# Pair-interaction sums on Trainium2: some groups folded by accumulating DMAs, halved groups summed two in one round

**Profile.** The page is one execution under the profiler, slowest core; times in us unless marked ns, Lnnn a source line. Parts: engine busy times, 40 slices in busy tenths (PEclk is TensorE's granted clock), DMA queues, the critical chain, the costliest instruction groups (busy, mean ns, idle before and its releaser), DMA issues.

```text
span 607.4 us, 22199 instructions
## 1 busy us (share of the span) xinstructions
PE 597.1 (98%) x10576; PEld 287.4 (47%) x10576; DVE 568.6 (94%) x496; ACT 16.2 (3%) x25; POOL 503.1 (83%) x114
## 2 busy tenths in 40 slices
PE   6999999999999999999999999999999999999997
PEld 1344444455455454445545545444445545444551
DVE  4999999999999999999999999999999899999982
ACT  0001000000000000000000000000000000000001
POOL 1979699889995979979999569996999677999680
PEclk9999999999999999999999999999999999999999
DMA  8994600163206150044310633006340245000000
GB/s 336 419 417 171 244 2 2 53 262 107 71 20 218 38 217 2 3 168 173 103 49 19 228 114 132 2 2 244 112 134 21 63 166 175 2 2 3 3 2 36
DMA packets 13482, 68.89 MB, mean 113 GB/s; under 512 B 1616, under 2 KB 1744, under 8 KB 11344
## 3 DMA queue, kind: packets, MB, share of 16 engines
q1 hardware_dynamic: 10368, 56.63, 25.8%
q10 hardware_dynamic: 3024, 10.84, 4.5%
HBM read 65.37 MB, written 2.10 MB: 111 GB/s over the span
## 4 chain that ended last, share of the span: by engine, by line
PE 98%; DMA 1%; ACT 1%; issue 0%; ACTq 0%
PE terms L247 78%; PE sums L277 16%; PE y_ps L315 4%; DMA k_sb<-in_k 1%; PE terms L344 0%; ACT L419 0%; ACT pair_sums L419 0%; PE y_ps L344 0%; ACT y_sb L423 0%; ACT products L423 0%; ACTq L425 0%; ACTq L422 0%; ACTq L418 0%
## 5 line engine op out<-in xcount | busy, mean ns | idle before, releaser
L247 PE MATMUL terms<-x_sb,k_sb 64*32 64x512 f32 x7936 | 588.0, 594 | 5.6 <-DMA k_sb<-in_k 5.4
L408 POOL TENSOR_TENSOR folds<-products 128x2048 f32<-128x2048 f32 x110 | 502.9, 4596 | 87.6 <-DVE products L398 86.8
L398 DVE TENSOR_TENSOR products<-terms,quad_x 128x1024 f32<-128x1024 f32 x448 | 514.5, 1215 | 26.2 <-PE terms L247 25.3
L247 PEld LDWEIGHTS terms<-x_sb,k_sb 64*32 64x32 f32 x7936 | 211.8, 106 | 234.0 <-issue 82.2
L277 PE MATMUL sums<-folds,sel_sb 64*32 64x512 f32 x1752 | 227.4, 589 | 0.5 <-ACT pair_sums L419 0.5
L277 PEld LDWEIGHTS sums<-folds,sel_sb 64*32 64x32 f32 x1752 | 55.9, 107 | 55.4 <-issue 29.8
L398 DVE TENSOR_TENSOR products<-terms,inner_x 128x1024 f32<-128x1024 f32 x48 | 55.5, 1217 | 1.6 <-PE terms L247 1.6
L315 PE MATMUL y_ps<-pair_sums,wt_sb 64*32 64x512 f32 x432 | 56.1, 589 | 0.0
L277 PE MATMUL sums<-products,sel_sb 64*32 64x512 f32 (+1 forms) x416 | 51.3, 589 | 0.0
L419 ACT COPY pair_sums<-sums 128x512 f32<-128x512 f32 x16 | 9.4, 586 | 451.9 <-PE sums L277 451.9
L277 PEld LDWEIGHTS sums<-products,sel_sb 64*32 64x32 f32 (+1 forms) x416 | 13.5, 107 | 12.4 <-issue 5.1
(11 more groups left out here) (1 smaller groups left out, 0.1 us busy)
## 6 DMA issues: line engine op xcount, KB each, us to landing
inner_x<-in_x_in SPq DMA_DIRECT2D x12, 2048.0 KB, 9.0
x_sb<-in_x SPq DMA_DIRECT2D x32, 512.0 KB, 9.2
quad_x<-in_x_quads SPq DMA_DIRECT2D x28, 512.0 KB, 4.0
k_sb<-in_k ACTq DMA_DIRECT2D x1, 1792.0 KB, 37.1
out_y<-y_sb ACTq DMA_DIRECT2D x7, 256.0 KB, 3.2
k_sb<-in_k ACTq DMA_DIRECT2D x1, 1536.0 KB, 30.7
k_sb<-in_k ACTq DMA_DIRECT2D x1, 1280.0 KB, 26.2
k_sb<-in_k ACTq DMA_DIRECT2D x4, 256.0 KB, 18.3
```

The lines of the kernel that those rows point to most:

```text
L247: mm = pe.matmul(terms[n % TERM_RING][32 * q:32 * q + 32, h, :], k_sb[64 * h:64 * h + 64, at + 32 * q:at + 32 * q + 32], x_sb[64 * h:64 * ...
L398: nc.vector.tensor_tensor(products[:, (G * t + g) % PRODUCT_RING, i], terms[n % TERM_RING][:, :, :], xi, ALU.mult).then_inc(products_ready, 1)
L408: nc.gpsimd.tensor_tensor(folds[:, f % FOLD_RING], z[:, :, 0, :], z[:, :, 1, :], ALU.add).then_inc(folds_ready, 1)
```

**Starting point.**

- time, median of 3: 608.92 us
- profiled execution, its own time: 609.27 us
- its span in the trace: 607.4 us
- TensorE busy: 597.1 us (98%)
- VectorE busy: 568.6 us (94%)
- GpSimd busy: 503.1 us (83%)
- ScalarE busy: 16.2 us (3%)
- DMA, mean over the span: 113 GB/s
- granted TensorE clock: 1.0 of full speed throughout

**Reference program.**

```python
NUM_FIELDS, EMB_DIM, D1 = 32, 64, 256          # 496 pairs i < j; batch 2048; everything float32
rows, cols = np.triu_indices(num_fields, k=1)
p = feat_emb[:, rows, :]
q = feat_emb[:, cols, :]
pij = jnp.einsum('bpe,dpe,bpd->bp', p, kernel, q)
return pij @ W.T + b
```

**Change tried.**

`products` and `folds` are replaced by `firsts` (7 slots) and `seconds` (3 slots): VectorE writes the even units of a group into one and the odd units into the other, and the fold is done in place, `firsts += seconds`. Four quad groups of each tile (2, 15, 21, 28; in the last tile three) are folded by a DMA that accumulates into SBUF, 128 partitions of 8 KB, and no longer by GpSimd. In twelve other groups (six pairs) GpSimd folds as before and then starts an accumulating DMA that adds 64 partitions of the folded group to the other 64; the two groups of a pair keep opposite halves, and one round, one half for each group, sums both. For this the order of the embedding dimensions on the partitions is changed (`stationary`, `x_quads`, `selectors`). GpSimd's queue issues these DMAs, at most 4 under way. Where each round rides is planned by `plan()`, at most one beside each pair of units. In the last tile the three first rounds of the second half of y move from the tail into the loop, and the last part of y is summed by VectorE. `POOL_UNITS` is empty, so that the code for it does nothing.

```diff
-PRODUCT_RING = 3
-FOLD_RING = 4
+FIRST_RING = 7
+SECOND_RING = 3
+DMA_RING = 4
...
-VISITS = {g + (2 if kind == "in" else 4 if g + 1 in IN_GROUP else 3): g for g, (kind, a, u) in enumerate(GROUPS)}
-VISITS = dict(sorted(VISITS.items()))
-
-Y_AT = {27: (0, 0), 28: (0, 1), 29: (0, 2), 34: (0, 3), 35: (1, 0), 36: (1, 1), 37: (1, 2), 38: (1, 3)}
+DMA_GROUPS = (2, 15, 21, 28)
+HALVED = ((0, 1), (4, 5), (8, 9), (13, 14), (18, 19), (25, 26))
+POOL_UNITS = ()
+
+LAG = {"pool": 6, "in": 3, "dma": 8, "halved": 8}
 LAST_UNFOLDED = (29, 30)
+HALF_OF = {g: h for pair in HALVED for h, g in enumerate(pair)}
...
+def plan():
+
+    due = []
+    for g, (kind, _, _) in enumerate(GROUPS):
+        if kind == "in":
+            due += [(2 * g + LAG["in"], ("sum", g, 0)), (2 * g + LAG["in"], ("sum", g, 1))]
+        elif g in HALF_OF:
+            if HALF_OF[g]:
+                due.append((2 * g + LAG["halved"], ("halved", *next(pair for pair in HALVED if g in pair))))
+        else:
+            due.append((2 * g + LAG["dma" if g in DMA_GROUPS else "pool"], ("sum", g, 0)))
+    slots, taken, last, groups, ends = {}, set(), 0, [], []
+
+    def put(at, item):
+        while at % (2 * G) in taken:
+            at += 1
+        taken.add(at % (2 * G))
+        slots[at] = item
+        return at
+
+    for at, item in sorted(due):
+        if item[0] == "halved" or item[2] == 0:
+            if groups and len(groups) % BANK_GROUPS == 0:
+                ends.append(last)
+                last += 1
+            groups += item[1:] if item[0] == "halved" else item[1:2]
+        last = put(max(at, last + 1), item)
+    ends.append(last)
+    at = 0
+    for o, k in [(0, 0), (0, 1), (0, 2), (0, 3), (1, 0), (1, 1), (1, 2), (1, 3)]:
+        at = put(max(at + 2, ends[k] + 2), ("y", o, k))
+    return dict(sorted(slots.items())), groups, ends
+
+
+SLOTS, SUM_ORDER, BANK_ENDS = plan()
+Y_ENDS = [max(at for at, item in SLOTS.items() if item[:2] == ("y", o)) for o in range(2)]
+
+LAST_Y = {57: 0, 58: 1, 59: 2}
+
+
+def tail(t, g):
+
+    return t == TILES - 1 and all(at >= 2 * G for at, item in SLOTS.items() if item[0] != "y" and g in item[1:3 if item[0] == "halved" else 2])
+
+
+def how_folded(t, g):
+    if GROUPS[g][0] == "in" or t == TILES - 1 and g in LAST_UNFOLDED:
+        return None
+    return "dma" if g in DMA_GROUPS and not tail(t, g) else "pool"
+
+
+def halved(t, g):
+    return g in HALF_OF and not tail(t, g)
+
+
+def by_pool(g, i):
+    return (g, i) in POOL_UNITS
+
+
+POOL_FOLDS = [(t, g) for t in range(TILES) for g in range(G) if how_folded(t, g) == "pool"]
+DMA_ADDS = [(t, g) for t in range(TILES) for g in range(G) if how_folded(t, g) == "dma" or halved(t, g)]
 
 
 def summed(t, g):
 
+    if g in HALF_OF:
+        g = next(pair for pair in HALVED if g in pair)[1]
     return G * t + SUM_ORDER.index(g) + 1
...
@@ -92,7 +160,8 @@
 def selectors():
     sel = np.zeros((128, 3, SEL_WIDTH), np.float32)
     for t in range(4):
-        sel[32 * t:32 * t + 32, 0, 28 + t] = 1
+        for h in range(2):
+            sel[64 * h + 16 * t:64 * h + 16 * t + 16, 0, 28 + t] = 1
...
                 w = 4 * a + 2 * pr + h
-                cols = [kernel[:, pair_index(4 * u + t, w), 32 * c:32 * c + 32] for t in range(4)]
+                cols = [kernel[:, pair_index(4 * u + t, w), 32 * c + 16 * b:32 * c + 16 * b + 16] for b in range(2) for t in range(4)]
...
-        products = sb("products", [128, PRODUCT_RING, GROUP, 2, COLS])
-        folds = sb("folds", [128, FOLD_RING, 2, 2 * COLS])
+        firsts = sb("firsts", [128, FIRST_RING, 2, 2 * COLS])
+        seconds = sb("seconds", [128, SECOND_RING, 2, 2 * COLS])
...
+        def wait_second_added(eng, t, g):
+
+            if how_folded(t, g) == "pool":
+                eng.wait_ge(folds_ready, POOL_FOLDS.index((t, g)) + 1)
+            else:
+                wait_dma_add(eng, t, g)
+
+        def home(t, g, i):
+
+            at = G * t + g
+            return (firsts[:, at % FIRST_RING], seconds[:, at % SECOND_RING])[i % 2][:, i // 2, :]
+
+        def wait_home(eng, t, g, i):
+
+            before = G * t + g - (FIRST_RING, SECOND_RING)[i % 2]
+            if before >= 0:
+                if i % 2 and how_folded(*divmod(before, G)):
+                    wait_second_added(eng, *divmod(before, G))
+                else:
+                    eng.wait_ge(groups_summed, summed(*divmod(before, G)))
+
...
+            def halved_sums(t, pair, h, second):
+
+                nonlocal rounds
+                if second:
+                    pe.wait_ge(sums_half_done, rounds)
+                else:
+                    wait_bank(t, pair[0])
+                wait_dma_add(pe, t, pair[h])
+                s = SUM_ORDER.index(pair[0])
+                mm = sum_rows(t, pair[h], 0, slice(64 * h, 64 * h + 64), 64 * h, False) if second or s % BANK_GROUPS \
+                    else first_rows(t, pair[h], h)
+                if second:
+                    mm.then_inc(groups_summed, 2)
+                else:
+                    mm.then_inc(sums_half_done, 1)
+                    rounds += 1
+
+            def first_rows(t, g, h):
+
+                r = 4 * (SUM_ORDER.index(g) % BANK_GROUPS)
+                for q in range(4):
+                    mm = pe.matmul(sums[32 * q:32 * q + 32, :], sel_sb[64 * h:64 * h + 64, 0, 28 - r:60 - r],
+                                   home(t, g, q // 2 * 2)[64 * h:64 * h + 64, COLS * (q % 2):COLS * (q % 2) + COLS],
+                                   start=True, stop=False, tile_position=(64 * h, 32 * q), skip_group_check=True)
+                return mm
...
+            def last_part(o):
 
                 for q in range(4):
-                    mm = pe.matmul(to[32 * q:32 * q + 32], wt_sb[:, k, 128 * o + 32 * q:128 * o + 32 * q + 32],
-                                   pair_sums[:, k, :], start=k == 0, stop=False, tile_position=(0, 32 * q),
+                    mm = pe.matmul(last_y[o][32 * q:32 * q + 32], wt_sb[:, BANKS - 1, 128 * o + 32 * q:128 * o + 32 * q + 32],
+                                   pair_sums[:, BANKS - 1, :], start=True, stop=False, tile_position=(0, 32 * q),
                                    skip_group_check=True)
-                return mm
+                mm.then_inc(last_y_ready, 1)
...
-                        two_units(t, g, 0, None, 0)
-                    else:
-                        two_units(t, g, 0, partial(half_sums, *which, 0), rounds % 2)
-                    if which[0] >= 0 and which[1] is not None and not folded(*which):
-                        two_units(t, g, 2, partial(half_sums, *which, 1), rounds % 2)
-                    elif part[0] >= 0 and len(part) == 3:
-                        two_units(t, g, 2, partial(half_y, *part), parts % 2)
-                    else:
-                        two_units(t, g, 2, None, 0)
+                    for i in (0, 2):
+                        at = 2 * g + i // 2
+                        of, item = (t, SLOTS[at]) if at in SLOTS else (t - 1, SLOTS.get(at + 2 * G))
+                        if t == TILES - 1 and at in LAST_Y:
+                            of, item = t, ("y", 1, LAST_Y[at])
+                        if (t, at) == (0, min(SLOTS)):
+                            pe.wait_ge(consts_landed, 32)
+                        if of < 0 or item is None:
+                            two_units(t, g, i, None, 0)
+                        elif item[0] == "sum":
+                            two_units(t, g, i, partial(half_sums, of, *item[1:]), rounds % 2)
+                        elif item[0] == "halved":
+                            two_units(t, g, i, partial(halved_sums, of, item[1:]), rounds % 2)
+                        else:
+                            two_units(t, g, i, partial(half_y, of, *item[1:]), parts % 2)
 
             last = TILES - 1
-            last_y = (y_ps[:, :], terms[(N * TILES - 3) % TERM_RING][:, 0, :])
-            sum_group(last, 28)
-            pe.wait_ge(products_ready, N * TILES - 2)
-            for k in range(BANKS - 1):
-                y_part(1, k, last_y[1])
-            sum_group(last, 29)
-            sum_group(last, 30)
+            for g in SUM_ORDER:
+                if tail(last, g):
+                    sum_group(last, g)
             pe.wait_ge(sums_saved, BANKS * TILES)
-            for o in range(2):
-                y_part(o, BANKS - 1, last_y[o]).then_inc(y_ready, 1)
+            pe.wait_ge(y_saved, 2 * TILES)
+            last_part(0)
+            last_part(1)
 
...
         @block.vector
         def _(dve):
             for t in range(TILES):
-                for g, (kind, a, u) in enumerate(GROUPS):
-                    if kind == "quad" and a == u + 1:
-                        dve.wait_ge(quad_landed[u], 16 * (t + 1))
-                    if kind == "in":
-                        dve.wait_ge(in_landed, 16 * (3 * t + a + 1))
-                    before = G * t + g - PRODUCT_RING
-                    if before >= 0:
```

(209 more changed lines are left out.)

36 lines of the change are left out of this document (19 added, 17 removed).

**Estimate beforehand.** TensorE and VectorE were taken to bind together, with floors of 586.0 and 585 us; some 3 us of waiting made a span of about 589, and 1.5 to 2 us beside it the predicted 590.5 us, range 586 to 603.

**After the run.** The edit cost 9.6% of the run time.

The changed kernel takes 666.66 us (664.35 to 673.31) against 609.12 us of the kernel before: a ratio of 1.096, 95% interval 1.088 to 1.104. The profiled execution has a span of 665.4 us, 58.0 us more than before.

A forecast was written before the change was run, and what follows sets the result against it.

The forecast's parts named there:

- 24 rounds go, worth 21.4 us of TensorE's path: TensorE from 20 to 590 us: 24 rounds of 16 matmul records removed at 0.89 us each, span 607.4 to 586.0 us.
- about 17 us that could be won: Middle of the run: of the 19 us that VectorE waits there, about 17 us can be won.
- VectorE's floor: VectorE over the whole span: 496 products make 568 us, plus 8.3 and 10.9 us, less about 2.7: 585 us.
- Some 3 us of waiting stay where the two floors meet: TensorE at 586.0 us and VectorE at 585 don't meet evenly: some 3 us of waiting stay, span about 589 us.
- The tail loses 2.7 us: Between VectorE's last product and the end: three rounds of y leave the tail, about 2.7 us less of 10.9.
- A few adds late by a microsecond or two: Adds meeting 2 MB loads: a few may miss the 9.5 us deadline by a microsecond or two; raises the range's upper end.
- GpSimd can pay for 63 issues up to 1.1 us each: GpSimd loses 15 folds, 69 us, and gets 63 DMA issues: no more to do if each costs 1.1 us or less.
- The strongest way to the other side, 0.45 us for each add, 618 us: Accumulating DMAs much slower than loads, or several GpSimd microseconds each: pipeline stands 28 us over 63 adds; slower had 0.12.
- A chance of 0.12: Whole kernel: the chance given to a slower result, beside 0.84 for faster and 0.04 for same.

**Why the prediction was wrong.**

**Main cause of the measured outcome.** The accumulating DMAs land too late for the buffers and for the fixed order of TensorE. With all 63 left out the kernel took 610.8 us in place of 666.7: 55.9 of the 57.5 us lost. The remaining 1.6 us is what the rest of the change does to the kernel before. The 55.9 us hold both the stalls and the lower clock that follows some of them (last section). Two things make the adds late, and each was changed by itself:

*An add behind another add in the same queue.* The chain of waits of the changed kernel from 252 us on, at group 15, which is folded by DMA right behind the halved groups 13 and 14:

```profile
252.82 4.84 POOL firsts L579
...
257.96 0.63 POOL firsts L560
258.59 11.13 DMA firsts<-seconds
...
269.75 1.24 DVE seconds L545
```

and VectorE in the timeline of that time:

```profile
265.73 1.22 DVE L545 TENSOR_TENSOR firsts<-terms,quad_x 128x1024 f32<-128x1024 f32 x1
269.75 1.23 DVE L545 TENSOR_TENSOR seconds<-terms,quad_x 128x1024 f32<-128x1024 f32 x1 [2.81 <-DMA firsts<-seconds]
```

GpSimd issues the halved add at 257.96 and the add of 1 MB 0.63 us later. The second lands 11.1 us after its issue; the adds of group 21, with no other right ahead of them, land in 7.0 to 7.5 us. VectorE wanted the slot of `seconds` at 266.95, 8.4 us after the issue, so an add alone would have been in time. Groups 2 and 15 did this in all four tiles, the eight direct waits of 32.3 us; VectorE never waited directly for groups 21 and 28. With the two moved one group on, the direct waits were 3.3 us. The longest of the eight, 11.1 us in tile 0, has the weights' loads as a second reason: that add landed 22.8 us after its issue, and with no group halved it still took 15.1 us there and VectorE waited 5.3. The Trainium skill, "DMA: Bandwidth & Descriptors", section "Two DMAs through the same engine are not ordered", says that within one queue of one DMA engine descriptors start in order but are pipelined. By that the second add starts moving only behind the first; the 11.1 us, beside 7.0 to 7.5 for an add alone, agree.

*An add beside loads.* The halved add of group 5 starts with the 3 MB of loads that follow group 6. The view of DMA issues for 364 to 374 us of the changed kernel:

```profile
inner_x<-in_x_in SPq DMA_DIRECT2D x1, 2048.0 KB, 12.9
x_sb<-in_x SPq DMA_DIRECT2D x2, 512.0 KB, 8.9
firsts<-firsts POOLq DMA_DIRECT2D x1, 512.0 KB, 11.7
```

An add of 512 KB that nothing disturbs takes 5.1 us; this one took 11.7, and TensorE, in whose order the sum is fixed, stood 3.07 us for it and VectorE 4.94. With the loads of tiles 1 to 3 cut to an eighth it took 6.6 us and the kernel 650.9 us, 15.7 less. The Trainium skill, on the same page, section "Queues, rings and completion order", says that a DMA engine takes turns, packet by packet, between the queues with work. Both got slower at once, the add and the 2 MB load (12.9 us, where the median before the change was 9.0), which agrees with it.

**Point by point.**

- *24 rounds go, worth 21.4 us of TensorE's path.* They went: 384 matmul records fewer, and 24 more because three rounds of y, 8 records each in the tail, take 16 each in the loop (10,576 records became 10,216). Their price failed. The forecast named about 17 us that could be won beside VectorE's floor (its own sum, a span of 607.4 becoming 589, makes 18.4), and in truth about 2.7 us came (613.4 us with the rounds, 610.8 without, both without adds).
- *Some 3 us of waiting stay where the two floors meet.* This was the step that failed for the rounds. VectorE's busy time was near the forecast (570 us against 568), but even without the adds it waited 22.9 us between its first and last product, where it had waited 19.6 before the change. The new plan lays a round beside each of nine pairs of units in a row (10 to 18 of a tile's 62, with what is left of the tile before). There TensorE has three rounds for two products of VectorE and falls behind; in the empty stretches it can be ahead by no more than the three buffers of `terms`. With the rounds spread over more of the slots, again without adds, the waits were 12.5 us and the time 600.3 us.
- *The tail loses 2.7 us.* It lost 1.5 us: from the last product's end to the end of the span it took 10.9 us before and takes 9.4 after.
- *A few adds late by a microsecond or two.* This step failed and made the sign wrong. I took the landing of loads (4.0 and 9.0 us for 0.5 and 2 MB) for that of adds, and each add by itself against 9.5 us. Alone they took 5.1 and 7.0 to 7.5 us and would have fitted; I did not lay the adds and loads of neighbouring groups on one line of time. There an add of 1 MB right behind another took 11 to 13 us (22.8 once, among the weights' loads) and an add of 0.5 MB beside loads 12, and VectorE stood 56.6 us in waits of up to 11.1 us. The page before had a sign of it that I passed over: the loads of `x_sb`, 0.5 MB too but issued beside 2 MB of `inner_x` in one queue, landed after 9.2 us and not 4.0.
- *GpSimd can pay for 63 issues up to 1.1 us each.* Right: 0.83 us (48 of them) and 1.15 us (15), 0.91 in the mean.
- *The strongest way to the other side, 0.45 us for each add, 618 us.* The pipeline did stand for the adds, at 0.9 us for each (55.9 / 63). The reason given for it is half right: an add of 0.5 MB alone lands in 5.1 us against 4.0 for a load, so it was the company of other DMAs more than the adds' own speed, and GpSimd spent no several microseconds on one. A chance of 0.12 was too low: nothing in the rows had shown an accumulating DMA.

**What to carry to other kernels.**

Before an engine's work is handed to a DMA, draw its issue, landing and deadline on one line of time together with every other DMA of that queue and every load burst; the price of one DMA alone says little where two share a queue. A TensorE that the trace shows busy throughout, beside a VectorE busy for 94%, does not say what removed work is worth: what counts is where, within the few buffers between them, one has more than the other. Moving extra rounds apart was worth 10.5 us, removing 24 of them where they were crowded 2.7.

**What the runs showed of the hardware.**

- A byte added from SBUF to SBUF held the DMA engines about twice as long as a byte loaded from HBM. The queues of the changed kernel (packets, MB, share of 16 engines):

```profile
q0 software_dynamic: 6000, 40.90, 34.1%
q1 hardware_dynamic: 10512, 56.89, 23.9%
```

  That is 0.341 x 16 x 665.4 / 40.90 = 89 us of one engine for each MB of the adds (q0) and 45 for the loads (q1).
- An add of 512 KB within SBUF lands in 5.1 us at best and one of 1,024 KB in 7.0. By the fit in the Trainium skill, "DMA: Bandwidth & Descriptors", section "Anatomy of one DMA — SWDGE (gpsimd) path", a plain DMA of 1 MB would take an estimated 4.4 us; the page gives nothing for accumulation, and no run here made the same DMA without it.
- A GpSimd fold that starts just behind an issue takes 4.84 to 4.91 us in place of 4.6.
- After some of the stalls TensorE ran at the lower of its two clock levels for a while, which makes a stall cost more than itself. VectorE had stood for 3.25 us up to 203.39, and TensorE 1.07 us behind it; in the two next stretches of 4 us the granted clock was 0.77 and 0.80, so for part of them 1.2 GHz:

```profile
203.00:207.00 4.00, 3.39 (x40) 0.99 (x44) 3.61 (x4) 0.00 (x0) 1.52 (x3) 0.77 0.44 68
207.00:211.00 4.00, 4.00 (x69) 1.67 (x58) 2.24 (x2) 0.00 (x0) 4.00 (x1) 0.80 0.34 64
```

  Up to 211.00 VectorE then waited 1.71 us more for TensorE, which since 203.50 had had no wait of over 0.4 us of its own. The price can be read where the same stall fell in two tiles: VectorE stood 2.81 us for the add of group 15 in tile 1 and 2.74 in tile 2, and from there to the same product of group 21 the same 240 matmul records followed, once with the clock at 1.00 and once with it lowered:

```profile
269.70:284.20 14.50, 14.19 (x240) 6.03 (x240) 13.78 (x12) 0.59 (x1) 10.96 (x5) 1.00 0.23 38
428.20:444.00 15.80, 15.53 (x240) 5.09 (x240) 13.97 (x12) 0.58 (x1) 12.29 (x6) 0.89 0.24 39
```

  That is 1.3 us for one fall of the clock. Over the whole run the mean granted clock was 0.972, so the clock cost at most an estimated 18.6 us (0.028 x 665.4) of the 55.9, and less, since TensorE stood for part of that time anyway. Without the adds the mean was 1.0, and no run kept the stalls without the lower clock.
